# Cross attention and a mixture of experts: row copies moved to ScalarE, routing and a transpose moved in the order

## The diff under test

The eightfold copy of a normalised row is done by ScalarE in four pieces (`row_copies`), straight from `xall` with the normalisation as scale and bias, in place of a DMA from `xrow`. `xrow`, now also made by ScalarE, is only the input of the router, and is made and transposed in step 3 of batch b for b - 1; the logits, the choice and the ranks follow in steps 0 and 1 of the next batch instead of 1 and 2, the weights in steps 2 and 3, and the first three sends in step 3 of that batch, the others in steps 0 and 1 of the one after. The transposes of q, with their copy, stand behind z of the next step and no longer at the end of their own.

```diff
--- before.py
+++ after.py
@@ -37,6 +37,7 @@
 QUAD = 4
 NT = -(-((NTOK * TOPK - NE) // P + NE) // UNROLL) * UNROLL
 NCASTS = 5
+PIECES = 4
 STATS = [(0, 1), (1, 4), (4, 8), (8, 12), (12, NB)]
 FOLDS = 4
 SPARE = NE * TPE
...
@@ -348,15 +348,6 @@
 
             def load_down(e0, e1):
                 sp.dma_start(wdn[0:FF, e0:e1, :], w_down[:, e0:e1, :]).then_inc(S["ld_down"], 16)
-
-            def copy_rows(b, d):
-                a = own(b, d)
-                sp.wait_ge(S["xrow_set"], after(b, d))
-                if a:
-                    sp.wait_ge(S["prefilled"], 9 * 16)
-                else:
-                    need(sp, S["sent"], at(b, d) * (TOPK * 16))
-                sp.dma_start(outrow[a][:, :, 0:D], xrow[:, :].unsqueeze(1).to_broadcast([P, TOPK, D])).then_inc(S["xcopy_set"], 16)
 
             def step(b, g):
                 first = isinstance(b, int) and b == -1 and g == 2
@@ -397,11 +388,6 @@
                 if isinstance(b, int) and b == NB and g == 1:
                     sp.wait_ge(S["s_mm"][NG - 1], NB)
                     sp.dma_start(wgu[:, MASK_AT:NE, :, :], w_gu[:, MASK_AT:NE, :, :]).then_inc(S["ld_gu"], 16)
-
-                if g == 3 and live(b, -2) and not own(b, -2):
-                    copy_rows(b, -2)
-                if isinstance(b, int) and b == NB + 1 and g == 0:
-                    copy_rows(b, -2)
 
             schedule(sp, step)
 
@@ -475,7 +461,8 @@
                 if choices[0] == 0:
                     pool.wait_ge(S["srow_set"], after(b, d))
                     pool.wait_ge(S["slots_set"], after(b, d))
-                    passed(pool)
+                pool.wait_ge(S["xcopy_set"], at(b, d) * PIECES + choices[-1] // (TOPK // PIECES) + 1)
+                passed(pool)
                 for k in choices:
                     nc.gpsimd.indirect_dma_start(rows.ap(), bass.IndirectOffsetOnAxis(ap=slots[:, a, k:k + 1], axis=0),
                                                  outrow[a][:, k, :], None).then_inc(S["sent_end" if a else "sent"], 16)
@@ -489,22 +476,20 @@
                 if isinstance(b, int) and b == 0:
                     rsqrt(g + 1)
 
-                if live(b, -3) and not own(b, -3):
-                    if isinstance(b, int) and b >= NB:
-                        choices = {0: range(4), 1: range(4, TOPK)}.get(g)
-                    else:
-                        choices = {0: range(3), 1: range(3, 6), 2: range(6, TOPK)}.get(g)
-                    if choices and not (isinstance(b, int) and b > NB):
-                        send(b, -3, choices)
+                d = -2 if g == 3 else -3
+                if g != 2 and live(b, d) and not own(b, d):
+                    some = (4, 4, 0) if isinstance(b, int) and b + d >= NB - 3 else (3, 3, 2)
+                    i = (g + 1) % NG
+                    if some[i]:
+                        send(b, d, range(sum(some[:i]), sum(some[:i + 1])))
 
                 d = -1
                 if g == 2 and live(b, d):
                     pool.wait_ge(S["var2"], after(b, d))
-                    nc.gpsimd.tensor_tensor(rstd2[:, :], mv2[:, 1:2], mhalf[:, 0:1], ALU.pow).then_inc(S["rstd2_set"], 1)
+                    nc.gpsimd.tensor_tensor(rstd[:, bass.ds(at(b, d), 1)], mv2[:, 1:2], mhalf[:, 0:1], ALU.pow).then_inc(S["rstd2_set"], 1)
 
             schedule(pool, step)
-            for b in range(NB + 1, NB + 3):
-                send(b, -3, range(TOPK))
+            send(NB + 1, -2, range(TOPK))
 
 
 
@@ -542,17 +527,47 @@
             act.wait_ge(S["fold_mm"], NG + 1)
             nc.scalar.activation(wk[:, :, LAT:P], pY[:, 0:DK * ROT].rearrange("p (k c) -> p k c", k=DK), ACT.Copy).then_inc(S["fold_ev"], 1)
 
+            def row_copies(b, d, first, end):
+
+                a = own(b, d)
+                each = TOPK // PIECES
+                if first == 0:
+                    act.wait_ge(S["shift2_set"], after(b, d))
+                    if a or (isinstance(b, int) and b + d == 0):
+                        act.wait_ge(S["prefilled"], 9 * 16)
+                    if not a:
+                        need(act, S["sent"], at(b, d) * (TOPK * 16))
+                for i in range(first, end):
+                    nc.scalar.activation(outrow[a][:, i * each:(i + 1) * each, 0:D],
+                                         xall[:, bass.ds(at(b, d), 1), :].to_broadcast([P, each, D]), ACT.Identity,
+                                         bias=shift[:, bass.ds(at(b, d), 1)], scale=rstd[:, bass.ds(at(b, d), 1)]
+                                         ).then_inc(S["xcopy_set"], 1)
+
             def step(b, g):
+
+                if cur := group(b, g, 3):
+                    d, gg = cur
+                    act.wait_ge(S["z_mm"][gg], after(b, d))
+                    nc.scalar.activation(zT[:, gg % 2], z2, ACT.Copy).then_inc(S["zT_ev"][gg], 1)
+
+                if cur := group(b, g, 1):
+                    d, gg = cur
+                    act.wait_ge(S["qT_mm"][gg], after(b, d))
+                    nc.scalar.activation(qT[:, gg % 2], t4, ACT.Copy).then_inc(S["qT_ev"][gg], 1)
 
                 if isinstance(b, int) and g in foldings(b, g):
                     act.wait_ge(S["fold2_mm"], foldings(b, g)[g] + 1)
                     n = 2 * foldings(b, g)[g]
                     nc.scalar.activation(wc[:, n:n + 2, :], pY[:, :].rearrange("p (n d) -> p n d", n=2), ACT.Copy).then_inc(S["fold2_ev"], 1)
 
-                if cur := group(b, g, 3):
-                    d, gg = cur
-                    act.wait_ge(S["z_mm"][gg], after(b, d))
-                    nc.scalar.activation(zT[:, gg % 2], z2, ACT.Copy).then_inc(S["zT_ev"][gg], 1)
+                ending = isinstance(b, int) and b >= NB
+                if not ending and g == 3 and live(b, -2):
+                    row_copies(b, -2, 0, 2)
+                late = isinstance(b, int) and b > NB
+                if g == 0 and live(b, -3) and not late:
+                    row_copies(b, -3, 2, 3)
+                if g == 1 and live(b, -3) and not late:
+                    row_copies(b, -3, 3, 4)
 
                 if g == 0 and live(b, 0):
                     act.wait_ge(S["kT_mm"], after(b, 0))
@@ -573,7 +588,14 @@
                     need(act, S["z_mm"][NG - 1], at(b, 0))
                     nc.scalar.activation(kval, ktok[:, 0:LAT], ACT.Copy).then_inc(S["kval_set"], 1)
 
-                if g == 2 and live(b, -2):
+                if g == 3 and live(b, -1):
+                    act.wait_ge(S["shift2_set"], after(b, -1))
+                    need(act, S["x2T_mm"], at(b, -1))
+                    nc.scalar.activation(xrow[:, :], xall[:, bass.ds(at(b, -1), 1), :].rearrange("p b d -> p (b d)"), ACT.Identity,
+                                         bias=shift[:, bass.ds(at(b, -1), 1)], scale=rstd[:, bass.ds(at(b, -1), 1)]
+                                         ).then_inc(S["xrow_set"], 1)
+
+                if g == 1 and live(b, -2):
                     act.wait_ge(S["ntop_set"], after(b, -2))
                     nc.scalar.activation(prob, logit, ACT.Exp, bias=ntop[:, :], scale=1.0).then_inc(S["prob_set"], 1)
 
@@ -595,14 +617,14 @@
                                                     accum_out=esum[:, gg % 2, a:a + 1])
                     last.then_inc(S["exp_set"][gg], 1)
 
-                if cur := group(b, g, 0):
-                    d, gg = cur
-                    act.wait_ge(S["qT_mm"][gg], after(b, d))
-                    nc.scalar.activation(qT[:, gg % 2], t4, ACT.Copy).then_inc(S["qT_ev"][gg], 1)
-
-                if g == 0 and live(b, -2):
-                    act.wait_ge(S["x2T_mm"], after(b, -2))
+                if g == 3 and live(b, -1):
+                    act.wait_ge(S["x2T_mm"], after(b, -1))
+                    need(act, S["lg_mm"], at(b, -1))
                     nc.scalar.activation(x2T, rowT, ACT.Copy).then_inc(S["x2T_ev"], 1)
+                if ending and g == 3 and live(b, -2) and not own(b, -2):
+                    row_copies(b, -2, 0, PIECES)
+                if ending and g == 0 and own(b, -2):
+                    row_copies(b, -2, 0, PIECES)
 
                 if g == 2 and live(b, 1) and live(b, 0):
                     act.wait_ge(S["inT_mm"], after(b, 1))
...
+            def weigh(b):
+
+                d = -2
                 dve.wait_ge(S["picked_set"], after(b, d))
                 V.reduce_sum(w8[:, :], picked[:, :, :], AX.X).then_inc(S["w8_set"], 1)
+
+            def fill_rows(b):
+
+                d = -2
+                a = own(b, d)
                 if a == 0:
                     need(dve, S["sent"], at(b, d) * (TOPK * 16))
                 if isinstance(b, int) and b + d == 0:
@@ -703,7 +726,6 @@
                 dve.wait_ge(S["psum_set"], after(b, d))
                 V.reciprocal(pinv[:, :], psum_[:, :]).then_inc(S["pinv_set"], 1)
                 dve.wait_ge(S["pinv_set"], after(b, d))
-                dve.wait_ge(S["xcopy_set"], after(b, d) * 16)
```

(92 more changed lines are left out.)

## What the kernel has to compute

```python
x = x + xattn(layernorm(x), ctx, seg)       # 16 heads, latent kv of 64, rope of 64,
                                            # scores masked to 8 ids back of seg, softmax, W_o
h = layernorm(x)                            # 128 tokens per batch, 256 features
probs = softmax(h @ W_router)               # 64 experts
top_w, top_idx = top_k(probs, 8); top_w /= sum(top_w)
comb = sum(one_hot(top_idx) * top_w)
g, u = h @ W_gate[e], h @ W_up[e]           # 96 wide
out = sum_e((silu(g) * u * comb[:, e]) @ W_down[e])
x = x + out
```

## Where the time went without the edit

| | |
|---|---|
| Time, median of 3 runs | 790.08 us (788.01 to 790.76) |
| Profiled execution, its own time | 788.16 us |
| Its span in the trace | 786.3 us |
| Mean granted TensorE clock | 0.954 of full speed |
| Busy: TensorE matmul, VectorE, ScalarE, GpSimd | 661.9, 452.0, 393.4, 387.9 us |
| Residual of batch 15 added to x (last of attention) | at 400.56 us |
| First load of expert tiles | at 447.89 us |
| Eight sends of a batch by GpSimd, from one start to the next | 1.26 us |

### Profiler output for the unedited kernel

One profiled execution on the slowest core, in us unless ns is written; L12 is line 12 of the kernel. 1 busy time (PEld: TensorE's weight loads), 2 busy tenths in 40 slices (PEclk: granted clock), 3 DMA queues, 4 the chain that ended last, 5 costly groups with the idle time before them and its releaser, 6 DMA issues.

```text
span 786.3 us, 14802 instructions
## 1 busy us (share of the span) xinstructions
PE 661.9 (84%) x3963; PEld 518.1 (66%) x3964; DVE 452.0 (57%) x1530; ACT 393.4 (50%) x1483; POOL 387.9 (49%) x419
## 2 busy tenths in 40 slices
PE   4899898988898988898732099999999999999575
PEld 4477566665565665566521088888898888899364
DVE  3566666766676766677636045555555555555175
ACT  2477566666666666566510055555555555555000
POOL 1221345564445565444542556666666676666200
PEclk9999999999999999999965599999999999999798
DMA  9999444323444423444458556555555555542598
GB/s 280 252 218 194 150 134 154 124 88 136 134 140 147 138 87 125 138 140 135 129 167 250 165 143 166 164 165 159 167 167 166 148 173 166 160 106 63 211 425 327
DMA packets 84024, 131.70 MB, mean 167 GB/s; under 512 B 13955, under 2 KB 69723, under 8 KB 81632
## 3 DMA queue, kind: packets, MB, share of 16 engines
q1 hardware_dynamic: 68640, 97.68, 44.1%
q0 software_dynamic: 15360, 33.74, 11.6%
HBM read 70.20 MB, written 52.76 MB: 156 GB/s over the span
## 4 chain that ended last, share of the span: by engine, by line
PE 41%; DMA 23%; POOL 19%; issue 10%; DVE 5%; SPq 1%; ACT 1%; POOLq 0%; DVEq 0%
POOL rows L480 15%; DMA wdn<-xrow 12%; PE pE L1073 7%; PE pS L1073 7%; DMA rows<-wdn,slots 5%; PE pY L1095 5%; PE pM L1095 5%; DMA wdn<-parts 4%; PE pT L1065 3%; PE pQ L1065 2%; POOL wdn L488 2%; PE pQ L947 2%; DVE wdn L743 1%; PE pR L1085 1%; PE pZ L1085 1%
## 5 line engine op out<-in xcount | busy, mean ns | idle before, releaser
L515 POOL DMA_INDIRECT parts<-scratch,idt x192 | 188.9, 984 | 99.4 <-issue 83.6
L480 POOL DMA_INDIRECT rows<-wdn,slots x120 | 125.3, 1045 | 113.7 <-DVE wdn L709 78.3
L868 DVE TENSOR_SCALAR idt<-xt,skip 128x1 int32<-128x1 f32 x192 | 41.0, 214 | 148.3 <-ACT act_ L622 148.3
L488 POOL TENSOR_TENSOR wdn<-wdn 128x256 f32<-128x256 f32 x64 | 47.1, 736 | 115.3 <-DVE wdn L729 114.7
L594 ACT ACTIVATE wdn<-pS,wdn 128x128 f32<-128x128 f32 x256 | 90.3, 371 | 23.0 <-DVE wdn L743 23.0
L1073 PE MATMUL pE<-wgu,xtT 128*128 x384 | 79.6, 330 | 0.0
L1073 PE MATMUL pS<-wgu,xtT 128*128 x384 | 78.8, 328 | 0.0
L963 PEld LDWEIGHTS pS<-wdn 128*128 128x128 f32 x512 | 67.2, 191 | 15.4 <-issue 13.5
L947 PE MATMUL pQ<-wdn 96*128 96x512 f32 x128 | 72.8, 651 | 0.4 <-ACT wdn L587 0.4
L617 ACT ACTIVATE xtT<-pQ 128x256 f32<-128x256 f32 x96 | 37.0, 385 | 68.7 <-PE pQ L1065 68.2
L1018 PE MATMUL pY<-wdn 128*128 128x256 f32 x256 | 67.6, 387 | 0.3 <-ACT wdn L555 0.3
(11 more groups left out here) (189 smaller groups left out, 1360.3 us busy)
## 6 DMA issues: line engine op xcount, KB each, us to landing
xt<-rows SPq DMA_DIRECT2D x192, 129.0 KB, 2.2
wdn<-xrow SPq DMA_DIRECT2D x15, 1024.0 KB, 6.2
wgu<-in_w_gu SPq DMA_DIRECT2D x16, 768.0 KB, 4.8
wgu<-parts SPq DMA_DIRECT2D x12, 1024.0 KB, 19.6
rows<-xt SPq DMA_DIRECT2D x8, 1032.0 KB, 11.2
wdn<-parts SPq DMA_DIRECT2D x4, 1024.0 KB, 29.0
parts<-scratch,idt POOLq DMA_INDIRECT x192, 2.9
wdn<-in_w_down SPq DMA_DIRECT2D x7, 384.0 KB, 6.4
```

Source lines behind the costliest of these rows:

```text
L480: nc.gpsimd.indirect_dma_start(rows.ap(), bass.IndirectOffsetOnAxis(ap=slots[:, a, k:k + 1], axis=0), outrow[a][:, k, :], None).then_inc(S ...
L488: nc.gpsimd.tensor_tensor(qs[:, gg % 2, :, LAT:P], ropet[:, 0], ropet[:, 1], ALU.add).then_inc(S["rope_set"][gg], 1)
L515: nc.gpsimd.indirect_dma_start(parts.ap(), bass.IndirectOffsetOnAxis(ap=idt[:, t % XB:t % XB + 1], axis=0), yt[:, p, :], None, bounds_chec ...
```

## Expected

The prediction took a loop through one row buffer, 23.5 us per batch, to bound the kernel; 790 us less 31 for the shorter period and 15 at the end of attention gave 744 us, range 729 to 764.

## Timing with the edit

The kernel now needs 6.6% less time.

The kernel after takes 736.12 us (median of 4 runs, 735.84 to 738.65) against 789.05 us (4 runs, 787.6 to 790.76) for the kernel before on the same chip: ratio 0.9336, 95% interval 0.9305 to 0.9366. The time lies inside the predicted range and 8 us under the predicted one. A period is the mean distance from one batch's residual addition to the next.

The account below looks back on a forecast made before the run.

Parts of the forecast that it names:

- A loop through one buffer bounds the kernel, TensorE does not: Batches 3 to 15: a loop of row copy, VectorE work, sends and landing sets 23.5 us; TensorE is busy 20.57.
- Without the DMA copy the loop shrinks to some 17 us and TensorE sets the pace: Attention loop: with ScalarE refilling the buffer and earlier routing, only sends, landing and copies remain, some 17 us.
- Period about 21.2 us, 31 us less: Attention batches: a period of about 21.2 us, 2.3 us less for 13.5 batches, saves 31 us.
- ScalarE's bunched work: ScalarE, one of four steps per batch: its new work bunched there may hold TensorE up by 0.6 us.
- The estimate of a 512-column row copy: ScalarE: each of four row copies takes 0.8 us, 0.59 us plus 0.21 for 256 more columns.
- Both idle pieces gone: TensorE, each batch: its waits of 1.7 us for xrow and 1.3 us for the rotated q disappear.
- The tail gives 15 us: End of attention: last residual to last rows landed takes about 32 us instead of 47, 15 us less.
- The expert tiles are unchanged: Expert tiles after attention: no change in their time.
- The way to slower: ScalarE's in-order copies delay zT, q, exponentials over 3 us per batch: period 24 us or more, 795 us; slower chance 0.03.

## Afterwards

### Why the prediction was right, and where its reasons were wrong

**The main cause.** The change took the kernel from 789.05 to 736.12 us. The kernel before was slow in a loop through one row buffer: row copy by DMA, then VectorE's next normalised row (`xrow`) and fill (weight and index written beside the copies), which waited for it, then eight sends, their landing, and the next copy; 23.4 us per batch, with TensorE's own work at 20.18. What took the loop off the critical path is that the change decouples the copy from VectorE and moves fill and sends to earlier steps. Freeing the copy of its neighbours alone (a source buffer of its own, and GpSimd alone waiting for it) took the kernel to 760.95 us, 0.9562 of the time before, at a period of 21.38 us; with the routing (the choice of experts, the fill and the sends) in its earlier steps as well, and the copy still a DMA of 1024 KB, it took 748.43 us at 20.18 us, TensorE's floor. That kernel also issued the copy ahead of the expert weights' load and had ScalarE make `xrow`, so the last 1.2 us per batch belong to these together, and the early routing with VectorE still waiting for the copy was not run. ScalarE's copies then brought it to 732.89 us without changing the period at all, and moving the transposes of q, which makes it the kernel after, cost some 3 us again.

**"A loop through one buffer bounds the kernel, TensorE does not": right.** Moving only q, which should take 1.3 us of idle time per batch from TensorE, gained nothing and even cost 0.9% (801.66 against 794.17 us).

**"Without the DMA copy the loop shrinks to some 17 us and TensorE sets the pace": the end state was right, the cause was not.** This is the step that failed. The forecast time didn't suffer by it: once the loop is shorter than TensorE's 20.18 us the period is TensorE's, whatever shortened the loop. The copy by DMA could stay: with fill and xrow no longer behind it, it fits in a batch of 20.18 us, beside 10.4 us from the first send's start to the last one's and 2.9 us until that has landed (with 5.1 us of copy, 18.4 us). What had to go was the VectorE work that waited for the copy's end (xrow, a minimum, the sums and the fill: 2.5 us in the kernel before) and GpSimd's sends in front of its rope addition, for which TensorE still waited 1.3 us per batch when only the copy had been freed. ScalarE's copies alone, in the old order, gave 765.37 us and a period of 22.14 us, so they do shorten the loop; but next to the routing they add nothing to the steady state. The 15 us that they saved there lie nearly all in two places that the prediction didn't name apart: 10.4 us before the loop's first residual and 3.9 us in the tail. In the first, the first row copy by DMA took 11.28 us among the early loads; TensorE stood idle for 7.1 us behind it, and the granted clock of its next 7 us was 0.54 of full speed, which made 3.2 us of work last 6.2. With each part alone the gain was 3.7% (copies) and 5.9% (routing and freed waits), and with both, q left where it was, 7.9%: the parts overlap, since both shorten one loop that TensorE overtakes at 20.18 us.

**"Period about 21.2 us, 31 us less": too small a gain.** The term was TensorE's 20.6 us plus 0.6 us for ScalarE's bunched work. The period is 20.47 us, 2.93 us less than before, and attention ends 40.2 us earlier: 3.8 us are gained up to the residual of batch 2, 32.2 us in the 11 periods up to that of batch 13, 4.2 us behind it. TensorE's floor is 20.18 us, 0.4 below the busy time that was taken for it, and ScalarE's hold-up 0.3 us, half of a term for which the prediction gave no row. The estimate of a 512-column row copy, 0.8 us, held: 0.83 us mean, ScalarE busy 17.46 us of 20.47.

**"Both idle pieces gone" through the transposes of q moved: wrong in its reason.** With the transposes of q put back and all else as in the kernel after, the kernel took 732.89 us and had no wait for the rotated q either; that wait went with the early routing, in whose order GpSimd has the rope addition done before TensorE asks for it. The move itself costs. With it, the scores of a group wait for a q copy that stands at the head of ScalarE's next step, behind the exponentials and zT, and the chain of waits leaves TensorE once per batch. With q put back the period is 20.18 instead of 20.47 us and the chain of a batch is TensorE alone. In the old order it is far worse: ScalarE's copies with q moved took 793.29 us, without it 765.37, because the q copy then stands behind row copies that wait for landed sends, 17.5 us in 12 batches.

**"The tail gives 15 us": 12.3 measured, and two of its terms were wrong.** The prediction said 32 us from the last residual to the tiles, for about 7 us of routing, two runs of eight sends without a gap and 2.6 us of landing; with its 1.26 us per send these add up to 29.8. It took 35.0. Its premise, batch 14 ready at the last residual, didn't hold. One row buffer still serves batches 13 and 14: batch 13's last send started 1.4 us behind that residual and took 4.50 us to land, and only then could ScalarE make batch 14's copies, so the first send started 8.4 us behind the residual. From there to the last send's start it took 23.8 us instead of 18.9, mostly by a pause of 4.96 us between the first send and the second (7.32 us in the kernel before), which the chain of waits puts to nothing that the profile shows. The pause's cause was not tried and stays open.

**"The expert tiles are unchanged": right**, 338.4 and 338.7 us.

**The way to slower** was ScalarE's in-order copies delaying zT, q and the exponentials. It is real, as the 793.29 us of copies with q moved show, but it needs the copies to wait for landings. In the loop of the kernel after they don't: the sends end a step earlier, and the copies sit in three steps. They wait once, in the tail, for batch 13's rows.

### What to carry to other kernels

Where a transfer stands in a loop, first ask what waits for it without need: a second small source buffer and the wait moved to the true consumer gave 34 us here, before anything about the transfer was changed. Read the loop as a sum and compare it with the next engine's floor; below that floor further cuts are worth only what they do at the two ends. And test the parts of a change one by one: of the three here, moving the transposes of q cost time in each of the three kernels in which it was tried.

### What the runs showed of the hardware

How long the last row send of a batch takes to land went with what else was issued near it. From its start to its landing it took 2.5 to 3.4 us in the loop of the kernel before, with a 768 KB load issued 1.43 us behind that start in each batch, and 2.9 us in a kernel where that load came 6 us behind. In the kernels with only q moved, and with the copies and q moved, it took 5.1 to 5.7 us wherever the load was issued 0.43 to 0.47 us behind. With 384 KB loads issued 0.9 us ahead, it took 4.4 to 4.7 us in the tail of the kernel after and of two variants of it. No run moved a load alone, so this is a pattern over traces and not a tested cause. The Trainium skill, page "DMA: Bandwidth & Descriptors", section "Issuing engines are not separate DMA queues", says that DMAs of SyncE, ScalarE and GpSimd run on the same 16 DMA engines and interleave; these landings agree with it.

The same DMA copy of 1024 KB took 5.0 to 5.1 us in most batches of the kernel with early routing, 6.2 us (median) in the kernel before, and 8.1 to 11.5 us for its first execution, among the early loads of four kernels. ScalarE's copies of the same rows took 0.80 to 0.87 us a piece in the whole kernel after.

A stall of TensorE can cost more than its own length. In the kernel with early routing and the DMA copy, 7.1 us of idle time were followed by 7 us at a granted clock of 0.54 of full speed, and work of 3.2 us took 6.2.
